# Fetching expert results two transfers to a slot, over eight slots, instead of in two runs of eight

### What does this kernel compute?

```
for each element x (512 x 128):
    x = x + rwkv_block(layernorm(x))         # shift, K, V, R, a scan over tokens, channel mix
    z = layernorm(x)
    h = z + attention(layernorm(z)) @ Wo
    m = layernorm(h)
    wts, idx = top_k(softmax(m @ Wg), 2)     # normalised weights
    ye[e] = gelu(m @ W1[e] + b1[e]) @ W2[e] + b2[e]
    sel = ye[idx, token]                     # two rows for each token
    out = x + h + sum(wts * sel)
```

### What was edited?

The function that starts the transfers takes a token chunk as well, and starts the two transfers of that chunk alone. The first element's four chunks are called for in slots 22 to 25, the second element's in slots 26 to 29; before, the first element's eight transfers stood in slot 26 and the second's in slot 29. The waits for the last stored tiles and for the combination of two elements earlier stay ahead of each element's first chunk.

```
-            def gather(b):
+            def gather(b, c):
                 group = b // 2
-                for n in range(group * TILES + TILES - 3, group * TILES + TILES):
-                    pool.wait_ge(y_out[n % 3], landed(n, 3))
-                if b >= 2:
-                    pool.wait_ge(combined.sem, combined.at(b - 2, 1))
-                for c in range(NT):
-                    for k in range(2):
-                        if b > 0:
-                            pool.wait_ge(gathered[k][c], 16 * b)
-                        pool.indirect_dma_start(YG[:, b % 2, c, k, :], None, YS[group % 2],
-                                                bass.IndirectOffsetOnAxis(IDX[:, b % 6, k, c:c + 1], 0)).then_inc(gathered[k][c], 16)
+                if c == 0:
+                    for n in range(group * TILES + TILES - 3, group * TILES + TILES):
+                        pool.wait_ge(y_out[n % 3], landed(n, 3))
+                    if b >= 2:
+                        pool.wait_ge(combined.sem, combined.at(b - 2, 1))
+                for k in range(2):
+                    if b > 0:
+                        pool.wait_ge(gathered[k][c], 16 * b)
+                    pool.indirect_dma_start(YG[:, b % 2, c, k, :], None, YS[group % 2],
+                                            bass.IndirectOffsetOnAxis(IDX[:, b % 6, k, c:c + 1], 0)).then_inc(gathered[k][c], 16)
...
                     if n >= 4 and n % 2 == 0:
-                        if s == 26:
-                            gather(n - 4)
-                        if s == 29:
-                            gather(n - 3)
+                        if 22 <= s < 22 + NT:
+                            gather(n - 4, s - 22)
+                        if 26 <= s < 26 + NT:
+                            gather(n - 3, s - 26)
```

### What does the profiler show before the change?

One profiled execution on the slowest core, in us unless ns is written; L12 is line 12 of the kernel. 1 busy time (PEld: TensorE's weight loads), 2 busy tenths in 40 slices (PEclk: granted clock), 3 DMA queues, 4 the chain that ended last, 5 costly groups with the idle time before them and its releaser, 6 DMA issues. The chain is left out here.

```text
span 1153.8 us, 15465 instructions
## 1 busy us (share of the span) xinstructions
PE 914.6 (79%) x5241; PEld 564.0 (49%) x5241; DVE 674.3 (58%) x1367; ACT 576.6 (50%) x830; POOL 429.2 (37%) x546
## 2 busy tenths in 40 slices
PE   2257888887888788988898889988988888887880
PEld 0133444443343445555565456555655455576760
DVE  3538567855787668556875686767764555340211
ACT  2024345333534375656656666666556665643430
POOL 4554133316432624162416661633153621023205
PEclk9586688658867899899989989989898988898995
DMA  7300231980000302122111322222103222235732
GB/s 209 100 10 1 82 97 48 296 267 28 1 1 1 103 26 61 60 87 60 61 35 63 99 64 74 71 66 64 61 20 107 79 73 86 83 106 183 216 119 59
DMA packets 113565, 95.88 MB, mean 83 GB/s; under 512 B 7200, under 2 KB 92879, under 8 KB 113487
## 3 DMA queue, kind: packets, MB, share of 16 engines
q1 hardware_dynamic: 109390, 86.50, 24.7%
q0 software_dynamic: 4096, 8.40, 2.3%
HBM read 55.53 MB, written 39.34 MB: 82 GB/s over the span
## 5 line engine op out<-in xcount | busy, mean ns | idle before, releaser
L1356 DVE TENSOR_REDUCE NM<-psB 128x2 f32<-128x1024 f32 x256 | 299.3, 1218 | 115.7 <-PE psB L1036 115.5
L845 ACT ACTIVATE PT<-psB 128x1024 f32<-128x1024 f32 x256 | 252.3, 1027 | 72.9 <-PE psB L1051 72.4
L1036 PE MATMUL psB<-KT,Q 24*128 24x512 f32 x512 | 114.4, 553 | 68.5 <-DVE NM L1356 43.7
L1139 PEld LDWEIGHTS psY<-W2B,H 128*128 128x128 f32 x960 | 126.9, 210 | 51.2 <-issue 48.1
L1139 PE MATMUL psY<-W2B,H 128*128 128x128 f32 x960 | 140.4, 301 | 11.1 <-DVE YT L1476 9.3
L1061 PE MATMUL psV<-PT,VA 128*32 128x512 f32 x1024 | 146.3, 645 | 1.1 <-ACT PT L845 1.1
L1128 PE MATMUL psA<-MX,W1B 128*128 128x256 f32 x480 | 127.7, 412 | 8.6 <-ACT MX L863 7.1
L875 ACT ACTIVATE H<-psA,W2B 128x256 f32<-128x256 f32 x240 | 100.8, 471 | 65.8 <-PE psA L1128 64.5
L1476 DVE TENSOR_TENSOR YT<-psY,W2B 128x256 f32<-128x256 f32 x60 | 25.0, 417 | 163.3 <-PE psY L1139 163.3
L1036 PEld LDWEIGHTS psB<-KT,Q 24*128 24x128 f32 x512 | 43.3, 201 | 155.0 <-DVE NM L1356 84.9
L1128 PEld LDWEIGHTS psA<-MX,W1B 128*128 128x128 f32 x480 | 91.6, 201 | 48.6 <-issue 26.9
(11 more groups left out here) (197 smaller groups left out, 1345.5 us busy)
## 6 DMA issues: line engine op xcount, KB each, us to landing
W2B<-w_rows SPq DMA_DIRECT2D x60, 322.0 KB, 3.2
W1B<-w_split SPq DMA_DIRECT2D x60, 256.0 KB, 2.8
pairs<-XT SPq DMA_DIRECT2D x2, 4992.0 KB, 17.9
outs<-XT SPq DMA_DIRECT2D x2, 4992.0 KB, 32.1
XT<-pairs SPq DMA_DIRECT2D x60, 128.0 KB, 2.1
outs<-YT SPq DMA_DIRECT2D x60, 128.0 KB, 1.8
w_rows<-W2B SPq DMA_DIRECT2D x8, 322.0 KB, 2.9
X<-in_L_attn_x_dram SPq DMA_DIRECT2D x8, 256.0 KB
```

Source lines behind the costliest of these rows:

```text
L845: act.activation(PT[:, (c % 2) * G + j:(c % 2) * G + j + 2, :], pair(n // 2), ACT.Exp, scale=SCALE).then_inc(t_taken.sem, 1)
L1036: pe.matmul(pair(n // 2)[:, n % 2, :], chunk(Q1[r, g, :], c), KT[r, g, :], start=True, stop=True).then_inc(s_full.sem, 1)
L1139: last = pe.matmul(chunk(psY, c), H1[:, n % 2, f, c * P:(c + 1) * P], W2B[:, n % 4, f * P:(f + 1) * P], start=(f == 0), stop=(f == NF - 1))
L1356: dve.tensor_reduce(NM[:, c, g * G + j:g * G + j + 2], pair(n // 2), AX_X, ALU.max, negate=True).then_inc(s_taken.sem, 1)
```

### What were the times without the change?

| | before |
|---|---|
| median of 3 runs | 1160.12 us (1156.03 to 1161.29) |
| profiled execution | 1155.47 us, span 1153.8 us |
| mean granted TensorE clock | 0.853 of full speed |
| TensorE busy | 914.6 us (79%) |
| VectorE busy | 674.3 us (58%) |
| ScalarE busy | 576.6 us (50%) |
| GpSimd busy | 429.2 us (37%) |
| the 64 transfers, on GpSimd | 62.3 us, 973 ns each |

### What did the forecast say?

The prediction took TensorE to bound the kernel around the change (busy 17.76 of 20 us). Some 8 us of delay, less one or two won back, with a microsecond for the clock, gave 1160 + 7 = 1167 us, range 1161.5 to 1171.5.

### Faster or slower?

Run time went up by 0.82%.

The change made the kernel slower: 1163.37 us against 1153.87 us, medians of 42 runs each (1156.83 to 1173.41 against 1147.48 to 1169.36), a ratio of 1.0082 with a 95% interval of 1.0062 to 1.0101, or 9.5 us (7.2 to 11.7 of 1153.87).

What follows compares the result with a forecast made beforehand.

Steps and rivals of the forecast that it cites:

- Where it acts: GpSimd's program order alone moves, and only in turn 4; in turns 6, 8 and 10 the sixteen transfers follow each other as before.
- The delay of the shift: On GpSimd in turn 4, the head's shift waits for the store and six transfers, about 1.25 us each: 8 to 9 us late.
- How much reaches TensorE: Mixes on VectorE, then the K projection on TensorE, wait for the shift: some 8 us there, as little later work can pass.
- the size of what is won back and of what comes later: Behind the delay the queues win back one or two microseconds; a lower clock may cost one; the sum is 7 us.
- the rival that these idle shares take up most of the delay: TensorE's idle shares in turns 4 to 8 take up most of the delay: about 1162 us; no chance of its own given.
- The clock: The granted clock, already 0.74 around the gap on TensorE, may fall with a longer gap and cost a microsecond.

### Why was the prediction right in its direction and path, and short in its size?

**The cause.** The changed kernel is slower because in turn 4 the shift step of element 6's head (the step that the K projection needs) stands behind six indirect transfers on GpSimd, and these wait for the last expert tile to be stored. It ran 8.40 us later, counted from that store's issue (10.07 us against 1.67), TensorE stood idle 7.00 us ahead of the K projection, the K projection came 7.1 us later and the sum of the attention output at the start of the next turn 7.3 us. With the shift alone put ahead of the transfers, and the transfers still spread over the slots, the kernel took 1149.33 us against 1151.40 before, a ratio of 0.9983 (0.9932 to 1.0035): the loss is gone.

**Where it acts: right.** The prediction said that only turn 4 changes, as GpSimd has nothing else between the transfers of turns 6, 8 and 10. The two traces show it: GpSimd's order differs at that one place, the other engines' nowhere.

**The delay of the shift: right, with one term missing.** Forecast: 8 to 9 us, from the landing of the store and 1.25 us for each of six transfers. These two terms alone add up to 7.7 to 8.1 us. With two, six and twelve transfers ahead the shift ran 5.08, 10.07 and 17.57 us after the store, so 1.25 us for each transfer; drawn back to none, that leaves 5.08 - 2 x 1.25 = 2.58 us for the store, 0.91 us beyond the 1.67 us of the kernel before. 0.91 + 6 x 1.25 = 8.41 us. The store landed 1.8 us after its issue, as forecast, but the first transfer began 2.69 us after it; these 0.9 us stood in no term, and the width of the forecast range took them in. The Trainium skill says in its GPSIMD Engine Reference, section "When to use GPSIMD", that a DMA issued through this engine has its descriptors generated by a pair of the engine's own cores. The trace fits that: a transfer kept the engine busy for 0.94 us, and the next began 1.25 us after its start.

**How much reaches TensorE: about right.** Forecast: some 8 us, less one or two. The K projection came 7.07 us late. The missing 1.33 us is slack: before, TensorE came to K only 1.40 us after its mix on VectorE was ready (651.35 and 652.75 us). The delay at K is still there 32 us later, at the sum of the attention output in the next turn (XZ), and at the end of the program. All are counted from the store; the delays are those of one profile each, and the ratio of the change is of 42 runs, the others of 4 against 7:

| transfers ahead of the shift | shift late | K late | sum in turn 5 late | end late | time against before |
|---|---|---|---|---|---|
| 0 | 0.0 us | 0.0 us | 0.0 us | 0.1 us | 0.9983 |
| 2 | 3.4 us | 2.1 us | 2.0 us | 3.4 us | 1.0034 |
| 6 (the change) | 8.4 us | 7.1 us | 7.3 us | 13.3 us | 1.0082 |
| 12 | 15.9 us | 14.6 us | 14.4 us | 17.1 us | 1.0156 |

**The step that was off: the size of what is won back and of what comes later.** The prediction let the queues win back one or two microseconds, put a microsecond on a lower clock and came to 7 us; measured were 9.5 us (7.2 to 11.7). The idle shares of TensorE behind the gap gave nothing back: from K to that sum all kernels took 31.4 to 31.8 us. So the rival that these idle shares take up most of the delay falls too. GpSimd was done with the transfers earlier, counted from K (the last one began 15.4 us after it in place of 18.8), but that did not help: its next step then waited 2.83 us for ScalarE.

On top came 1.75 us in the rest of turn 5: from the sum to the next head's norm the kernel before took 73.57 us at a granted clock of 0.97, the changed one 75.32 us at 0.95. With the shift ahead of all transfers that stretch took 73.66 us, at 0.98; with it behind two or twelve it took 74.82 us at 0.98 and 76.34 us at 0.93. So each delayed kernel loses more there. The traces show where: between the same two steps of ScalarE in turn 5 the kernel before and the one with the shift ahead of all transfers took 4.52 us, at a granted clock of 1.00, the changed kernel and the one with two transfers ahead 6.14 and 6.13 us, at 0.72. With twelve ahead the stretch just before these steps took 22.70 us at 0.77, in place of 19.92 us at 0.91. So the low clock came in the delayed kernels at another place, and there it cost time; why it came just there was not isolated and stays open. Together this gives 8.40 us at the shift, less 1.33 us of slack ahead of K, 0.19 us from K to the sum and 1.75 us in the rest of turn 5: 9.0 us of the 9.5 measured. From that norm to the end the kernel before and all four variants took 395.8 to 396.0 us, so the delay stayed as it was there. The changed kernel's profile took 400.1 us there; these 4.2 us show in no other delayed kernel, and nothing ties them to the change.

That the time itself, 1163.37 us, came within 3.7 us of the forecast of 1167 is in part luck: the forecast started from 1160.12 us, the median of the first three runs, where all 42 gave 1153.87, and it put the increase 2.5 us too low. The two errors partly cancelled.

**The clock: about the size that was put on it, but not near the gap.** The prediction allowed a microsecond for a lower clock after the longer gap. The clock did fall, to 0.56 (most of the time at the lower of its two levels, 1.2 GHz) from the K to the R projection, which then took 6.50 us in place of 4.15. The kernel before had its own low stretch just behind, however (0.81 from the R projection to that sum, 27.44 us), and there the changed one was faster (0.93, 25.28 us). From K to the sum it came to 0.19 us; what the clock cost came in turn 5 (1.6 us between those two steps of ScalarE). With the gap filled by matmuls whose results are thrown away, K to R took 4.05 us again and R to the sum 27.65 us at 0.75: the low clock was moved, not removed. The Trainium skill says in TensorE: Matmul & The Clock Gate, part 1, that "the default state is throttled, and activity releases the throttle". The trace agrees for the gap, with 0.56 behind 7.00 us of idling; it also shows 0.81 in a stretch in which TensorE was busy 22.61 of 27.44 us.

### What carries over to other kernels?

Where an engine runs a fixed order, look for the one place at which a moved block passes another step, and ask what that block waits for: here three of the four turns with transfers kept their order, and the whole delay began in the fourth. Transfers that wait for a store belong behind every step that feeds the bottleneck, and each costs its issue time on the engine (here 1.25 us) to whatever stands behind it. Before counting on idle shares to win a delay back, check whether the steps behind it hang on the delayed one; here a delay of 7 us on TensorE arrived at the next turn whole, and in the variants it was still there at the end.

### What did the hardware show unexpectedly?

A gap of 2.01 us on TensorE already went with a lower clock behind it (0.69 over the next 5.48 us): the K projection's row took 1.70 us there, 1.12 us without a gap and 2.07 us behind gaps of 7.00 and 14.50 us.

The runs of one and the same kernel spread with the granted clock: on the chip of the experiments four runs of the kernel before took 1149.0 to 1151.4 us at a mean clock of 0.862 or 0.863, and three took 1157.1 to 1157.2 us at 0.850 to 0.852. In the six profiles the spread lies ahead of the place that the change touches: up to the store of the last expert tile, where the kernels run the same instructions, they took 640.3 to 649.5 us at clocks of 0.84 to 0.81. That spread of 8 to 9 us is nearly as large as the effect, so with four runs of each changed kernel the delays within the trace, counted from one event, told more than the ratios.
